# Attention and feed-forward block: loads moved to ScalarE's queue, fewer adds on GpSimd, another order of work

**Profile.** How to read it: one execution, slowest core, us unless ns; L and a number is a source line. 1 busy time by engine, 2 the same in 40 slices (tenths; PEclk the granted TensorE clock), 3 DMA queues, 4 the chain that set the end, 5 groups by cost and what they waited for, 6 DMA issues and landing times.

```text
span 1593.8 us, 24481 instructions
## 1 busy us (share of the span) xinstructions
PE 1420.4 (89%) x9256; PEld 655.4 (41%) x9256; DVE 731.8 (46%) x1246; ACT 571.5 (36%) x1081; POOL 615.8 (39%) x380
## 2 busy tenths in 40 slices
PE   4899999999999979999988878888988888797998
PEld 2455445444545434444333333333433333233443
DVE  6665355545454311267655555555655555301111
ACT  4443133323333200005555545555555555530000
POOL 4221122222222100003555556666555555666443
PEclk9999999999999989999999999999999999899999
DMA  6453232322232372211222221122222221024543
GB/s 234 152 165 113 66 79 59 79 60 72 67 79 59 93 200 79 80 53 48 69 69 62 65 57 46 47 69 69 70 69 69 62 65 28 17 85 158 158 145 119
DMA packets 145396, 136.85 MB, mean 86 GB/s; under 512 B 83744, under 2 KB 112416, under 8 KB 145120
## 3 DMA queue, kind: packets, MB, share of 16 engines
q1 hardware_dynamic: 79264, 118.92, 25.4%
q10 hardware_dynamic: 66048, 16.78, 4.9%
HBM read 93.06 MB, written 42.47 MB: 85 GB/s over the span
## 4 chain that ended last, share of the span: by engine, by line
PE 56%; POOL 25%; issue 12%; ACT 3%; DMA 2%; DVE 1%; SPq 1%; POOLq 0%; ACTq 0%; DVEq 0%
PE ps L979 38%; POOL arena L588 21%; PE ps L1115 4%; PE ps L1054 4%; PE ps L1138 3%; PE ps L1143 2%; PE ps L1032 2%; ACT arena L721 2%; PE ps L1148 2%; POOL arena L567 1%; PE ps L1057 1%; POOL small L530 1%; DMA v_scr<-arena 1%; PE ps L1118 1%; ACT arena L729 1%
## 5 line engine op out<-in xcount | busy, mean ns | idle before, releaser
L979 PE MATMUL ps<-arena 128*128 128x512 f16 x3584 | 795.9, 382 | 28.7 <-DVE arena L857 9.8
L979 PEld LDWEIGHTS ps<-arena 128*128 128x128 f16 (+1 forms) x3584 | 349.8, 98 | 446.1 <-issue 13.5
L588 POOL TENSOR_TENSOR arena<-arena 128x2048 f32<-128x2048 f32 (+1 forms) x96 | 330.6, 3444 | 473.2 <-ACT arena L721 466.1
L886 DVE TENSOR_REDUCE arena<-ps 128x1 f16<-128x512 f32 (+3 forms) x768 | 380.1, 551 | 282.7 <-PE ps L1057 247.5
L721 ACT ACTIVATE arena<-ps 128x512 f32<-128x512 f32 (+3 forms) x768 | 332.4, 493 | 170.2 <-PE ps L1118 77.8
L1115 PE MATMUL ps<-arena 128*128 128x512 f16 (+3 forms) x768 | 252.2, 337 | 113.6 <-ACT arena L721 111.9
L1054 PE MATMUL ps<-arena 127*128 127x512 f16 (+3 forms) x768 | 240.3, 334 | 0.0
L1115 PEld LDWEIGHTS ps<-arena 128*128 128x128 f16 x768 | 75.4, 99 | 288.6 <-ACT arena L721 189.3
L857 DVE TENSOR_SCALAR arena<-ps 128x1024 f32<-128x1024 f32 x48 | 58.8, 1225 | 253.4 <-PE ps L979 226.1
L1138 PE MATMUL ps<-arena 128*32 128x512 f32 (+3 forms) x1536 | 163.9, 508 | 0.4 <-ACT arena L729 0.2
L555 POOL TENSOR_TENSOR arena<-arena 128x1024 f16<-128x1024 f32 x32 | 68.0, 2125 | 125.4 <-ACT arena L698 125.4
(11 more groups left out here) (51 smaller groups left out, 873.6 us busy)
## 6 DMA issues: line engine op xcount, KB each, us to landing
arena<-in_x SPq DMA_DIRECT2D x32, 512.0 KB, 4.5
arena<-in_wqkv_t SPq DMA_DIRECT2D x48, 256.0 KB, 4.0
base_scr<-arena SPq DMA_DIRECT2D x16, 512.0 KB, 2.8
q_scr<-arena ACTq DMA_DIRECT2D x16, 512.0 KB, 4.1
k_scr<-arena ACTq DMA_DIRECT2D x16, 512.0 KB, 4.4
arena<-k_scr SPq DMA_DIRECT2D x16, 512.0 KB
arena<-q_scr SPq DMA_DIRECT2D x32, 256.0 KB
v_scr<-arena SPq DMA_DIRECT2D x16, 512.0 KB, 2.9
```

Source lines behind the costliest of these rows:

```text
L588: nc.gpsimd.tensor_tensor(acc[:, :, at:HALF], former, p32[k % PSLOTS][:, :, 0:w], ALU.add)\
L886: ins = nc.vector.tensor_reduce(negm[s % 2][:, at:at + 1], ps[:, NATB[use(s, pos) % RB], col:col + width], AX, ALU.max, negate=True)
L979: ins = nc.tensor.matmul(dst[c], lhs(k, a), wparts[:, k, b, c * HALF:(c + 1) * HALF], start=(k == 0 and (a, b) == order[0]), stop=(k == KT ...
```

**Timings so far.**

| what | before |
|---|---|
| time, median of 3 (lowest to highest) | 1600.59 us (1596.76 to 1603.05) |
| profiled execution: its own time / its span | 1595.62 us / 1593.8 us |
| TensorE busy | 1420.4 us, 89% |
| VectorE busy | 731.8 us, 46% |
| GpSimd busy | 615.8 us, 39% |
| ScalarE busy | 571.5 us, 36% |
| mean granted clock of TensorE | 0.957 |

**Reference program.**

```python
xn = _layernorm(x)
qkv = clip(xn @ Wqkv.T, -8, 8); q, k, v = split(qkv)
q = _layer_norm(q, q_ln_w, q_ln_b); k = _layer_norm(k, k_ln_w, k_ln_b)
scores = einsum('bqhd,bkhd->bhqk', q, k) * scale + slopes * rel      # 32 heads
scores = where(causal, scores, -1e30)
probs = softmax(scores, axis=-1)
out = einsum('bhqk,bkhd->bqhd', probs, v).reshape(B, S, D_MODEL) @ Wout.T
ffn = xn @ (mean|W| * sign(W)).T + bias
return x + out + ffn
```

**Modification.** The seven loads of queries and keys for the group after next, and the load of values for the next one, are issued by ScalarE instead of SyncE: the values after the exponential at (2, 3), the seven parts after the last exponential of chunks 3 to 9. GpSimd adds up key tiles 1 to 5 of the second half only; tiles 6 and 7 become DIRECT. GpSimd's places for the normalisation and the low half, ScalarE's for the high half, TensorE's for the products with values, and the numbers of nat items per chunk are changed. No value of the result is computed from other terms than before.

```diff
-        NATS = [4, 3, 3, 2, 5, 4, 4, 4, 5, 4, 2, 2]
+        NATS = [3, 4, 1, 3, 1, 5, 5, 4, 4, 4, 5, 3]
...
-        PV_AFTER = {(1, 0): [-2], (2, 0): [-1], (2, 3): [0], (4, 2): [1], (5, 2): [2], (6, 2): [3],
-                    (7, 1): [4], (8, 1): [5], (8, 3): [6], (10, 0): [7, 8], (11, 2): [9]}
+        PV_AFTER = {(0, 2): [-2], (2, 0): [-1], (2, 3): [0], (4, 2): [1], (5, 2): [2], (6, 2): [3],
+                    (7, 1): [4], (8, 1): [5], (9, 1): [6], (10, 1): [7], (11, 0): [8, 9]}
...
-        DIRECT = [qb == 0 or t == 0 for qb, t in CHUNKS]
-        ADDS = QT - 2
+        ADDED = range(1, 6)
+        DIRECT = [qb == 0 or t not in ADDED for qb, t in CHUNKS]
+        ADDS = len(ADDED) - 1
         def adds_for(k):
-            n, (qb, t) = k // NC, CHUNKS[k % NC]
-            return ADDS * n + (max(1, t - 1) if qb == 1 and t > 0 else 0)
+            n, c = k // NC, k % NC
+            return 0 if DIRECT[c] else ADDS * n + max(1, CHUNKS[c][1] - 1)
...
-        def load_stack(eng, n):
+        def load_part(eng, n, part):
...
+            if part == 0:
+                dst, src = ks[s][0:DH], hk[0:DH]
+            elif part == 1:
+                dst, src = ks[s][DH:3 * DH], hk
+            elif part == 2:
+                dst, src = ks[s][3 * DH:3 * DH + 3], k_extra[h0:h0 + GH].rearrange("j r t -> r j t")
+            else:
+                a, again = (part - 3) // 2, (part - 3) % 2
...
+            eng.dma_start(dst, src).then_inc(stack_ld[s], 16)
...
@@ SyncE, each group
-                    if n == 1:
-                        for s in range(2):
-                            sp.wait_ge(v_st[s], stored(NT // 2))
-                    if n < GROUPS - 1:
-                        load_vg(sp, n + 1)
-                    if n + 2 < GROUPS:
-                        sp.wait_ge(st_done, NC * GH * n)
-                        load_stack(sp, n + 2)
@@ GpSimd, each group
-                    if not DIRECT[c] and CHUNKS[c][1] > 1:
+                    if not DIRECT[c] and CHUNKS[c][1] > ADDED[0]:
                         add_in(n, c)
                     if n > 0:
                         if c == 0:
                             o_norm(n - 1, 0)
-                        if c == 2:
+                        if c == 3:
                             o_low(n - 1, 0)
-                        if c == 6:
+                        if c == 5:
                             o_norm(n - 1, 1)
-                        if c == 9:
+                        if c == 10:
                             o_low(n - 1, 1)
@@ ScalarE, each group
                         exps(n, c, j)
                         if n > 0:
-                            if (c, j) == (0, 3):
+                            if (c, j) == (2, 1):
                                 o_high(n - 1, 0)
                             if (c, j) == (2, 0):
                                 os_copy(n - 1, 1)
-                            if (c, j) == (8, 1):
+                            if (c, j) == (9, 0):
                                 o_high(n - 1, 1)
+                            if (c, j) == (2, 3) and n < GROUPS - 1:
+                                if n == 1:
+                                    for s in range(2):
+                                        act.wait_ge(v_st[s], stored(NT // 2))
+                                load_vg(act, n + 1)
+                            if j == 3 and 3 <= c < 3 + LOADS and n + 2 < GROUPS:
+                                load_part(act, n + 2, c - 3)
```

More of the change, by code:

```diff
@@ L330, in build_program @@
         SCALE = float(DH) ** -0.5
-        def load_stack(eng, n):
+        LOADS = 7
+        def load_part(eng, n, part):
             b, h0, s = n // NG, n % NG * GH, n % STACKS
@@ L337, in load_stack @@
             hk = k_scr[h0:h0 + GH, :, toks].rearrange("j r t -> r j t")
[L338 to L342, removed]
-                cols = slice(a * HALF, (a + 1) * HALF)
-                eng.dma_start(qs[s][0:2 * DH, a], hq[:, :, cols]).then_inc(stack_ld[s], 16)
-                eng.dma_start(qs[s][2 * DH:3 * DH, a], hq[0:DH, :, cols]).then_inc(stack_ld[s], 16)
+            if part == 0:
[6 more added lines that the diff above has]
+                a, again = (part - 3) // 2, (part - 3) % 2
+                cols = slice(a * HALF, (a + 1) * HALF)
+                if again:
+                    dst, src = qs[s][2 * DH:3 * DH, a], hq[0:DH, :, cols]
+                else:
+                    dst, src = qs[s][0:2 * DH, a], hq[:, :, cols]
+            eng.dma_start(dst, src).then_inc(stack_ld[s], 16)
         def stack_loaded(n):
-            return 16 * 7 * (n // STACKS + 1)
+            return 16 * LOADS * (n // STACKS + 1)
         def load_vg(eng, n):
@@ L459, in _ @@
             for n in range(STACKS):
-                load_stack(sp, n)
+                for part in range(LOADS):
+                    load_part(sp, n, part)
             store_v(0, 0)
@@ L583, in add_in @@
                 pool.wait_ge(exp_done, GH * (k + 1))
-                if t == 2:
+                if t == ADDED[1]:
                     need(pool, pv_done, n * NC)
                 need(pool, add_done, adds_for(k) - 1)
-                former = p32[(k - 1) % PSLOTS] if t == 2 else acc[:, :, at:HALF]
+                former = p32[(k - 1) % PSLOTS] if t == ADDED[1] else acc[:, :, at:HALF]
                 nc.gpsimd.tensor_tensor(acc[:, :, at:HALF], former, p32[k % PSLOTS][:, :, 0:w], ALU.add)\
```

**Effect.** New time over old: 0.9492, so faster.

| | before | after |
|---|---|---|
| time, median (lowest to highest) | 1598.67 us (1595.71 to 1603.05), 4 runs | 1518.74 us (1512.19 to 1521.68), 4 runs |
| span of the profiled execution | 1593.8 us | 1517.1 us |
| mean granted clock of TensorE | 0.957 | 0.983 |

The ratio is 0.9492, 95% interval 0.9453 to 0.9532: 80 us faster. The stages ahead of the attention did not move: the first scores start at 722.5 us before and 722.7 us after. The last product starts its long run at 1442.88 us before and at 1364.77 us after, so the time went out of the attention.

What follows compares the result with a forecast made beforehand. TensorE, busy 36.7 of 44.3 us per attention group, would bound it but for one wait; -7.5 + 1.0 + 0.5 = -6.0 us, fifteen times, -90 us, nothing for the tail: 1510 us, between 1493 and 1540.

Steps and rivals of the forecast that it cites:

- about 7.5 us of wait go: Attention, per group of four heads: ScalarE's wait for GpSimd's normalisation before the high half (L739) goes, -7.5 us.
- 1.0 us of sums comes back: Attention, per group: the sums of key tiles 6 and 7, now on TensorE, add 8.0/13 + 5.2/13 = 1.0 us.
- 0.5 us for the issues and for a late add: Attention, per group: load issues moved to ScalarE (4.7 us, mostly covered) and a late add were allowed +0.5 us.
- I count nothing for the clock: TensorE's clock of 0.92 in the group should rise a little; counted only as cancelling small new waits.
- The way to the other side: Issues inside exponentials and GpSimd's reciprocal wait free slots late; each group waits 8 us anew, about 1610 us; slower 0.04.

**Why the prediction was right, and where a term was off.**

The forecast was 1510 us, between 1493 and 1540; the time is 1518.74 us.

**The main cause.** Before, ScalarE stood 7.5 us per group of heads ahead of the f16 copy of a normalised output (o_high), because GpSimd's list had all six adds of the sums before that normalisation. TensorE, with three score banks, stood too and then ran at a lowered clock. Two parts of the change end this: ScalarE makes the copy later, behind the exponential of chunk 2, head 1, and GpSimd makes four adds, not six. With the copy asked later and nothing else, the kernel took 1547.4 us (53 us less than before): the stand went, but TensorE waited 3.06 us per group at the closing product for the last add. With two adds fewer as well, and nothing else, it took 1482.5 us (117 us less): TensorE was idle 0.7 us of a 36.0 us period, against 7.7 of 44.3 before. Fewer adds without the later copy were not run; by the timeline of before the two adds are 3.75 us of the work ahead of the normalisation, so about half of the stand would stay (an estimate). The rest of the change took some 36 us back, and the whole gave 80.

**Step: "about 7.5 us of wait go".** Right for that wait. In the kernel after, the copy waits for GpSimd 2 times in the whole run, 18.3 us in total and both times at the end of the attention, against 32 times and 156.3 us before. TensorE's idle time, though, fell by 4.4 us a group, because of the late add below. And the forecast took the later ask and the dropped adds as one thing that frees one wait. They free two: the second, 3.06 us at the closing product, was hidden by the first. No wait of before shows it, but there the last add ends at 1114.6 us, and the closing product, at 1118.73 us, would come at 1111.2 us without the 7.5 us of the stand.

**Step: "1.0 us of sums comes back".** Right. In the trace after (850 to 1320 us, 12 groups), the products with ones of these two shapes take twice what they took before:

```profile
L1152 PE MATMUL ps<-arena 128*32 128x256 f32 x192 | 14.8, 379 | 0.0
...
L1152 PE MATMUL ps<-arena 128*32 128x128 f32 x192 | 9.7, 273 | 0.0
```

That is (14.8 + 9.7)/12 = 2.0 us a group, against (8.0 + 5.2)/13 = 1.0 us before.

**Step: "0.5 us for the issues and for a late add".** This is the term that was mis-sized, by the late add. The change puts the second half's normalisation before GpSimd's first add, where it waits for reciprocals that come by way of DRAM; the add started 5.9 us late in the group shown, and ScalarE stood 2.4 to 4.7 us at chunk 9, head 0, for the slot that this add frees. With that one normalisation moved behind the first add, the kernel took 1480.6 us, 38 us less, or 39.4 - 36.3 = 3.1 us per group, clock included, where 0.5 us was allowed. The eight issues on ScalarE cost nothing that shows: that kernel has them there and takes 1480.6 us, the kernel with two parts only has them on SyncE and takes 1482.5 us (the two differ in the order table and other places as well).

**Step: "I count nothing for the clock".** Too low, and it covered part of the error. Between before and after the busy time per group fell by 0.5 us with 1.0 us of work added, so the clock gave about 1.5 us. The sum by terms: -7.7 + 3.3 of idle, +1.0 of sums, -1.5 of clock, -4.9 us per group where -6.0 was said. With the two parts alone the busy time fell to 387.94/11 = 35.3 us at clock 1.00, so the clock gave 2.4 us there. That 1510 us came within 9 us of the measured time is thus in part luck: a clock counted at nothing and a late add counted at almost nothing have opposite signs.

**The way to the other side.** The forecast named it: GpSimd's wait for the reciprocals ahead of its first add. It is real, but took back 38 of some 118 us, not all. The 1610 us given for it also do not follow from its own terms: -7.5 + 1.0 + 8 = +1.5 us per group, fifteen times, would be some 1620 us.

**The rest of the change.** Moving the loads to ScalarE's queue helps here because the reciprocals were put in the critical place. With the loads back on SyncE the kernel took 1549.9 us, 31 us more; yet with the normalisation behind the first add, a kernel with the loads on ScalarE's queue and one with them on SyncE's are the 2 us named above apart; that the move is worth nothing there was not tried alone. The order table is worth nothing measurable: with the old one 1523.0 us, and the intervals overlap. The old one has the reciprocals written 2.9 us earlier, but right behind a large load, and they land later by 2.1 us.

**The dropped adds are worth the same with and without the late start.** With six adds in the kernel after, it took 1586.0 us, 67 us more; in the kernel before with the later copy, six adds against four make 65 us (1547.4 and 1482.5 us). In both the place is the closing product, where TensorE waits for the last add, up to 3.2 us per group, and the clock falls with it, from 0.98 to 0.93 and from 1.00 to 0.94.

What stays open: why groups of the kernel after take 38.3 us in one stretch and up to 41.0 us in another. The long ones have the longer wait at chunk 9, head 0, and a clock of 0.92 to 0.96, but what makes the reciprocals land later there was not tried. Whether the later copy is needed beside the dropped adds was not run either.

**What to carry to other kernels.**

On an engine that works its list in order, an instruction that waits for a round trip through DRAM belongs behind the work that others need soon, not before it; here one such place cost 38 us of 1519. When one wait is to be removed, look for the next deadline of the same engine: two things stood behind the last add of GpSimd, the normalisation and the closing product, and removing the stand for one of them alone brought less than half of what both brought (53 of 117 us). The time of that next deadline can be read ahead: take the stand off the timeline and see what comes before its input is ready. And test the parts of a compound change one by one: two of them gave 117 us, all together 80.

**What the runs showed of the hardware.**

A stand of 7.5 us cost TensorE more than its length: the clock was 1.00 ahead of it and 0.66 over the 8 us behind it, and with the stands gone (idle 0.7 us a group) it stayed at 1.00 over eleven groups. The closing product right behind the stand took 1059 ns a matmul, and 592 ns in the kernel after. An add of 128x2048 f32 on GpSimd took 4.55 us; the Trainium skill, "GPSIMD Engine Reference", section "Elementwise — side-by-side cycle accounting", has 4497 ns for such an add of 2048 elements, which agrees. A small write to DRAM took 5.4 to 6.6 us from its issue to the issue of its reader in the kernel before, where it was issued behind eight loads on the same queue, and 1.4 to 3.5 us in the kernel after, with the loads on the other queue. The other queue alone does not do it: with the old order table the loads were there too, the write came 1.35 us behind the issue of a 512 KB load, and it took 3.2 to 4.8 us.
